# An adaLN block of a state-space layer and a channel mix: h rounded behind tanh, the dt product ahead of the output product, and the second norm's statistics over two tokens read alternately from PSUM

### What does this kernel compute?

```python
h = _layernorm(x) * (1 + ca) + sa
# attention part
u, gate = jnp.split(jnp.einsum('bld,ed->ble', h, W_in), 2, axis=-1)
b_t = jnp.einsum('bld,nd->bln', u, W_state)
dt_t = jnp.minimum(jax.nn.softplus(jnp.einsum('bld,nd->bln', u, W_dt) + b_dt), DT_MAX)
decay = jnp.clip(jnp.exp(-dt_t * rate), 0.0, 1.0)
# scan over the tokens: state = d_t * state + (1.0 - d_t) * bt
y = jnp.einsum('bln,dn->bld', hs, W_C)
z = y * jax.nn.silu(gate) + h * D
x = x + ga * jnp.einsum('bld,ed->ble', z, W_out)
# channel mix
h = _layernorm(x) * (1 + cb) + sb
xr = mu_r * h + (1.0 - mu_r) * h_prev      # h_prev: h of the token before
xk = mu_k * h + (1.0 - mu_k) * h_prev
r = jax.nn.sigmoid(jnp.einsum('btc,dc->btd', xr, W_r))
k_act = jnp.square(jax.nn.relu(jnp.einsum('btc,dc->btd', xk, W_k)))
x = x + gb * (r * jnp.einsum('btc,dc->btd', k_act, W_v))
```

### What was edited?

On TensorE the high part of the dt product of sequence a moves into the step before, between the value product and the output product; the dt low part then follows the first half of the key product; and the low part of the output product is no longer interleaved with the next step's key product, but follows the high part at once. On ScalarE h is rounded right behind tanh, both halves of z are rounded together, the state is rounded behind the square for `k_hi`, and the offsets move between the two roundings of xk. On VectorE `ln1_rows` stands between the two halves of mixing, the first residual ahead of the second one, and `clipped` ahead of `scaled`. On GpSimd `h_lo` is made around `z_lo`, one step earlier, and `ln1_rows` ahead of the second norm's scale. The statistics of the second norm use one instruction for two groups of 128 tokens, whose elements it reads alternately, so that each of its two result halves is one token's mean and sum of squares; the five small VectorE instructions go, and GpSimd forms the variance with one added instruction.

```diff
@@ -91,8 +91,8 @@
         scale_neg = sb("scale_neg", [P, CH, NB])
         rows1_d = nc.dram_tensor("rows1_spread", [NB, 2, T], F32).ap()
         RSTD, SHIFT = 0, 1
-        stats2 = sb("stats2", [P, 2, TT, 6])
-        mv2 = sb("mv2", [P, 2, 5, TT])
+        stats2 = sb("stats2", [P, 2, TT // 2, 6])
+        spread2 = sb("spread2", [P, 2, TT])
         rstd2 = sb("rstd2", [P, 2, TT])
         xn2 = sb("xn2", [P, TT, C])
         shift2 = sb("shift2", [P, TT])
...
@@ -135,6 +135,12 @@
         ps_n, ps_r = slot[2], slot[3]
 
 
+        def tokens2(k):
+            return stats2[:, k % 2].rearrange("p q (e s) -> p (q e) s", s=3)
+
+        def mean2(k):
+            return tokens2(k)[:, :, 1]
+
         def ps_o(k):
             return slot[1] if k < WHOLE else slot[3]
 
...
@@ -467,40 +473,28 @@
                         pe.wait_ge(done, d + 1)
                     half(k_out, wl_hi, MIX_K, xk_hi, 0, first=True)
                     half(k_out, wl_lo, MIX_K, xk_hi, 0)
-                if split(c):
-                    pe.wait_ge(zlo_ok[0], c - WHOLE + 1)
-                    half(o_out, wl_hi, OUT, z_lo, 0)
+                if live(b) and b > WHOLE:
+                    pe.wait_ge(hlo_ok[0], b)
+                    pe.wait_ge(hlo_ok[1], b)
+                    half(dt_out, wf_hi, 0, h_lo, 0)
+                    half(dt_out, wf_hi, 0, h_lo, 1, last=True).then_inc(dt_ps, 1)
+                    for i in range(CH):
+                        half(b_out, wf_hi, NS, h_hi, i, first=(i == 0))
+                        half(b_out, wf_lo, NS, h_hi, i)
                 if live(d) and d < LAST:
                     pe.wait_ge(xkhi_ok[1], d + 1)
                     half(k_out, wl_hi, MIX_K, xk_hi, 1)
                     if c == LAST:
                         token_stats(c)
                     half(k_out, wl_lo, MIX_K, xk_hi, 1)
-                if split(c):
-                    pe.wait_ge(zlo_ok[1], c - WHOLE + 1)
-                    half(o_out, wl_hi, OUT, z_lo, 1, last=True).then_inc(o_ps, 1)
+                if live(d) and d < LAST:
+                    for i in range(CH):
+                        pe.wait_ge(xklo_ok[i], d + 1)
+                        last = half(k_out, wl_hi, MIX_K, xk_lo, i, last=(i == CH - 1))
+                    last.then_inc(k_ps, 1)
                 if live(b) and b > WHOLE:
-                    pe.wait_ge(z_ok[0], b)
-                    pe.wait_ge(z_ok[1], b)
-                    pe.wait_ge(hhi_ok, b)
-                    for i in range(CH):
-                        half(dt_out, wf_hi, 0, h_hi, i, first=(i == 0))
-                        half(dt_out, wf_lo, 0, h_hi, i)
-                if live(d) and d < LAST:
-                    pe.wait_ge(xklo_ok[0], d + 1)
-                    half(k_out, wl_hi, MIX_K, xk_lo, 0)
-                if live(b) and b > WHOLE:
-                    for i in range(CH):
-                        half(b_out, wf_hi, NS, h_hi, i, first=(i == 0))
-                        half(b_out, wf_lo, NS, h_hi, i)
-                if live(d) and d < LAST:
-                    pe.wait_ge(xklo_ok[1], d + 1)
-                    half(k_out, wl_hi, MIX_K, xk_lo, 1, last=True).then_inc(k_ps, 1)
-                if live(b) and b > WHOLE:
-                    pe.wait_ge(hlo_ok[0], b)
-                    pe.wait_ge(hlo_ok[1], b)
-                    half(dt_out, wf_hi, 0, h_lo, 0)
-                    half(dt_out, wf_hi, 0, h_lo, 1, last=True).then_inc(dt_ps, 1)
+                    half(b_out, wf_hi, NS, h_lo, 0)
+                    half(b_out, wf_hi, NS, h_lo, 1, last=True).then_inc(b_ps, 1)
                 if 1 < c < LAST:
                     token_stats(c)
                 if live(d):
@@ -511,9 +505,6 @@
                         pe.wait_ge(tanh_ok, d)
                     half(r_out, wl_hi, MIX_R, xr_hi, 0, first=True)
                     half(r_out, wl_lo, MIX_R, xr_hi, 0)
-                if live(b) and b > WHOLE:
-                    half(b_out, wf_hi, NS, h_lo, 0)
-                    half(b_out, wf_hi, NS, h_lo, 1, last=True).then_inc(b_ps, 1)
                 if live(b) and b > WHOLE:
                     before(pe, relu_ok, b - 1)
                     gate_high(b)
@@ -604,6 +595,13 @@
                 if live(d) and d < LAST - 1:
                     pe.wait_ge(klo_ok[0], d + 1)
                     half(v_out(d), wl_hi, MIX_V, k_lo, 0)
+                if live(a) and a > WHOLE:
+                    pe.wait_ge(hhi_ok, a)
+                    pe.wait_ge(z_ok[0], a)
+                    pe.wait_ge(z_ok[1], a)
+                    for i in range(CH):
+                        half(dt_out, wf_hi, 0, h_hi, i, first=(i == 0))
+                        half(dt_out, wf_lo, 0, h_hi, i)
                 if live(b):
                     before(pe, tanh_ok, d + 1 if live(d) else 0)
                     if split(b):
@@ -622,6 +620,10 @@
                     pe.wait_ge(zhi_ok[1], b - WHOLE + 1)
                     half(o_out, wl_hi, OUT, z_hi, 1)
                     half(o_out, wl_lo, OUT, z_hi, 1)
+                    for i in range(CH):
+                        pe.wait_ge(zlo_ok[i], b - WHOLE + 1)
+                        last = half(o_out, wl_hi, OUT, z_lo, i, last=(i == CH - 1))
+                    last.then_inc(o_ps, 1)
                 elif live(b):
                     pe.wait_ge(z_ok[1], b + 1)
                     half(o_out, w_late, OUT, z, 1, last=True).then_inc(o_ps, 1)
...
@@ -767,26 +769,18 @@
 
             for s in STEPS:
                 a, b, c, d = s, s - 1, s - 2, s - 3
-                if split(c):
-                    act.wait_ge(z_ok[1], c + 1)
-                    nc.scalar.copy(z_hi[:, 1], z[:, 1]).then_inc(zhi_ok[1], 1)
                 if 0 < d < LAST:
                     rounded_xk(d, 0)
+                if live(a) and a > WHOLE + 1:
+                    offsets(a)
                 if 0 < d < LAST:
                     rounded_xk(d, 1)
-                if live(b) and b > WHOLE:
-                    rounded_h(b)
                 if live(d) and d > 0:
                     rounded_xr(d, 0)
+                    rounded_xr(d, 1)
                 if live(b) and b > WHOLE:
                     nc.scalar.preload_act_table_set("natural_log_exp_and_others")
-                if live(d) and d > 0:
-                    rounded_xr(d, 1)
-                if live(a) and a > WHOLE + 1:
-                    offsets(a)
-                if live(b):
-                    if b > WHOLE:
-                        exponential(b)
+                    exponential(b)
                 if live(d) and d < LAST:
                     act.wait_ge(k_ps, d + 1)
                     before(act, klo_ok[0], d)
@@ -796,8 +790,6 @@
                     if b > WHOLE:
                         decays(b)
                         nc.scalar.preload_act_table_set("silu_and_others")
-                if split_state(b) and b > WHOLE:
-                    rounded_state(b)
                 if live(d):
                     if d < LAST:
                         act.wait_ge(relu_ok, d + 1)
@@ -824,11 +816,13 @@
                             act.wait_ge(v_ps, d)
                             nc.scalar.activation(k_hi[:, i], k_act[:, i], ACT.Square).then_inc(khi_half_ok[i], 1)
                             nc.scalar.activation(k_act[:, i], k_act[:, i], ACT.Square).then_inc(half_k_ok[i], 1)
+                if split_state(b) and b > WHOLE:
+                    rounded_state(b)
+                if live(d) and c < LAST:
+                    nc.scalar.activation(k_act[:], k_act[:], ACT.Square).then_inc(kact_ok, 1)
                 if live(b):
                     if b > WHOLE:
                         gate_silu(b)
-                if live(d) and c < LAST:
-                    nc.scalar.activation(k_act[:], k_act[:], ACT.Square).then_inc(kact_ok, 1)
                 if live(d) and c < LAST:
                     gate(d)
                 if d == LAST:
@@ -841,6 +835,8 @@
                     nc.scalar.activation(r_gate[:, 1], ps_r[:, 1], ACT.Tanh, scale=0.5).then_inc(tanh_ok, 1)
                     act.wait_ge(x2_ok[1], d + 2)
                     act.dma_start(out_d[d, P:, quarter[1]], x2[:, d % 2, 1, quarter[1]]).then_inc(s_out[d % 2], 16)
+                if live(a) and a > WHOLE:
+                    rounded_h(a)
                 if live(c) and c < LAST:
                     act.wait_ge(t3_ps, c + 1)
                     before(act, xk_ok[0], c)
@@ -848,9 +844,10 @@
                     before(act, xr_ok[0], c)
                     previous(REC, 0, c).then_inc(prev_ok[0], 1)
                 if split(b):
-                    act.wait_ge(z_ok[0], b + 1)
                     before(act, o_ps, b)
-                    nc.scalar.copy(z_hi[:, 0], z[:, 0]).then_inc(zhi_ok[0], 1)
+                    for i in range(CH):
+                        act.wait_ge(z_ok[i], b + 1)
+                        nc.scalar.copy(z_hi[:, i], z[:, i]).then_inc(zhi_ok[i], 1)
                 if live(c) and c < LAST:
                     before(act, xr_ok[1], c)
```

(73 more changed lines are left out.)

### Where does the old version spend its time?

How to read it: one execution, slowest core, us unless ns; L and a number is a source line. 1 busy time by engine, 2 the same in 40 slices (tenths; PEclk the granted TensorE clock), 3 DMA queues, 4 the chain that set the end, 5 groups by cost and what they waited for, 6 DMA issues and landing times.

```text
span 363.1 us, 5298 instructions
## 1 busy us (share of the span) xinstructions
PE 350.8 (97%) x1576; PEld 260.0 (72%) x1576; DVE 319.0 (88%) x575; ACT 294.7 (81%) x396; POOL 273.8 (75%) x257
## 2 busy tenths in 40 slices
PE   8999898999999999999999999999999999999995
PEld 4667575776868777686868768687777768688754
DVE  3878899999998999989899999989999998968846
ACT  4677678889798888979898897979889797978484
POOL 2242659969797996979799797979879697776642
PEclk9999999999999999999999999999999999999999
DMA  8942330422424042241405124140403211010013
GB/s 285 405 174 58 116 116 2 143 89 61 173 58 175 3 149 84 68 166 58 173 8 179 49 84 149 58 176 17 158 0 108 68 58 60 1 60 1 0 59 117
DMA packets 18557, 36.01 MB, mean 99 GB/s; under 512 B 4960, under 2 KB 5728, under 8 KB 18400
## 3 DMA queue, kind: packets, MB, share of 16 engines
q1 hardware_dynamic: 17808, 35.19, 28.1%
q10 hardware_dynamic: 720, 0.48, 0.4%
HBM read 27.22 MB, written 8.44 MB: 98 GB/s over the span
## 4 chain that ended last, share of the span: by engine, by line
PE 43%; ACT 26%; DVE 20%; issue 7%; POOL 2%; DMA 1%; ACTq 0%; SPq 0%; DVEq 0%; POOLq 0%
PE slot L286 38%; ACT prev L660 10%; DVE stats L886 5%; DVE state L1002 4%; ACT k_hi L818 3%; ACT k_act L831 3%; ACT silu L714 3%; DVE slot L994 3%; DVE dt L989 2%; ACT dt L683 2%; ACT z_hi L772 2%; PE slot L300 1%; DMA w_in<-weights_in 1%; ACT r_gate L649 1%; PE slot L293 1%
## 5 line engine op out<-in xcount | busy, mean ns | idle before, releaser
L1172 POOL TENSOR_TENSOR xr_lo<-xr,xr_hi 128x512 fp32r<-128x512 f32 x32 | 54.0, 1690 | 0.2 <-ACT xr_hi L704 0.2
L660 ACT ACTIVATE prev<-slot,mod,mix_prev 128x512 f32<-128x512 f32 x64 | 46.3, 786 | 0.7 <-PE slot L601 0.3
L1172 POOL TENSOR_TENSOR xk_lo<-xk,xk_hi 128x512 fp32r<-128x512 f32 x30 | 38.3, 1295 | 8.3 <-ACT xk_hi L698 8.3
L286 PE MATMUL slot<-h_hi,wf_hi 128*128 128x512 f32 x120 | 43.8, 406 | 0.0
L1207 POOL TENSOR_TENSOR rstd<-mv,half_neg 128x4 f32<-128x4 f32 x16 | 16.1, 1006 | 36.7 <-DVE mv L901 36.7
L1172 POOL TENSOR_TENSOR k_lo<-k_act,k_hi 128x512 fp32r<-128x512 f32 x30 | 38.2, 1293 | 7.3 <-ACT k_act L867 4.2
L286 PE MATMUL slot<-h_hi,wf_lo 128*128 128x512 f32 x120 | 42.6, 395 | 0.0
L1226 POOL TENSOR_TENSOR h_lo<-h,h_hi 128x512 fp32r<-128x512 f32 x28 | 35.7, 1297 | 2.4 <-ACT h_hi L679 2.4
L286 PE MATMUL slot<-h_lo,wf_hi 128*128 128x512 f32 x120 | 35.0, 396 | 0.0
L1278 POOL TENSOR_TENSOR z_lo<-z,z_hi 128x512 fp32r<-128x512 f32 x26 | 33.6, 1296 | 0.8 <-ACT z_hi L772 0.6
L951 DVE TENSOR_SCALAR xn<-slot,mv,rstd 128x256 f32<-128x256 f32 x62 | 29.2, 532 | 0.0
(11 more groups left out here) (166 smaller groups left out, 1010.3 us busy)
## 6 DMA issues: line engine op xcount, KB each, us to landing
x_ch<-x_ch_in SPq DMA_DIRECT2D x16, 512.0 KB, 3.9
x_tok<-x_tok_in SPq DMA_DIRECT2D x15, 512.0 KB, 5.4
x_out<-wmod SPq DMA_DIRECT2D x15, 512.0 KB, 3.1
spread_rows<-rows_spread SPq DMA_DIRECT2D x13, 512.0 KB, 4.1
wmod<-wmod_in SPq DMA_DIRECT2D x1, 1024.0 KB, 8.8
w_in<-weights_in SPq DMA_DIRECT2D x1, 1024.0 KB, 11.5
w_in<-weights_in SPq DMA_DIRECT2D x1, 512.0 KB, 4.7
wmod<-wmod_in SPq DMA_DIRECT2D x1, 512.0 KB, 5.7
```

The source lines that it names most:

```text
L286: ins = nc.tensor.matmul(out, w[:, c, at + d * P:at + (d + 1) * P], x[:, c, :], start=first, stop=last)
L660: return nc.scalar.activation(prev[:, mix, i, 1:T + 1], ps_n[:, i, :], ACT.Identity, bias=mod_at(SHIFT2 + i, k), scale=mix_prev[:, mix, i, ...
L1172: nc.gpsimd.tensor_tensor(lo, x, hi.bitcast(F32), ALU.subtract).then_inc(done, 1)
```

### How fast was the old version?

| | |
|---|---|
| time, median of 3 runs | 364.83 us (364.75 to 367.57) |
| profiled execution, its own time | 364.98 us |
| its span | 363.1 us |
| PE (TensorE matmul) busy | 350.8 us, 97% |
| DVE (VectorE) busy | 319.0 us, 88% |
| ACT (ScalarE) busy | 294.7 us, 81% |
| POOL (GpSimd) busy | 273.8 us, 75% |
| granted TensorE clock | 1.00 in every stretch |
| chain that ended last, by engine | PE 43%, ACT 26%, DVE 20%, issue 7%, POOL 2%, DMA 1% |

### What was expected?

TensorE was taken to bound the steady stretch, with 1.0 us of hidden gaps per 21.0 us step. Filling them gives 20.1 us, plus 0.3 taken back 20.4; 0.6 us over twelve steps, 7.3 in all: 357.5 us, range 352.5 to 364.5.

### Faster or slower?

Change in run time: -2.2%.

| | before | after |
|---|---|---|
| time, median | 365.06 us (364.75 to 367.57, 4 runs) | 357.26 us (356.85 to 357.46, 4 runs) |
| ratio, 95% interval | | 0.9775 [0.9752, 0.9798] |
| span of the profiled execution | 363.1 us | 355.7 us |
| PE busy | 350.8 us, 97% | 343.8 us, 97% |
| DVE busy, instructions | 319.0 us, 575 | 311.1 us, 463 |

PE is 97% busy on both sides of a gain of 2.2%: the share says nothing of how tightly the matmuls follow each other. The Trainium skill, "Trainium Kernel Development and Optimization", Performance Expectations, calls matmul busy time a bad metric for the distance to roofline. This case agrees: the share stood still while the time fell.

A forecast was written before the change was run, and what follows sets the result against it.

The forecast's parts named there:

- TensorE's matmuls left about 1.0 us of hidden gaps in a step of 21.0 us: On TensorE in the steady stretch: 20.0 us of streaming in a 21.0 us step, so 1.0 us of hidden gaps.
- the gaps would be closed because the dt product stands between k_lo and z_hi: On TensorE: four dt matmuls (0.94 us) fill the wait for pieces delivered just in time; gaps filled, a step takes 20.1 us.
- dt would end 2 to 3 us earlier against the key product, and clip, decay and scan with it: dt ends after four more key matmuls, about 2 to 3 us earlier against the key product; clip, decay, scan run earlier.
- the statistics matter as 0.8 us of VectorE's load: On VectorE: five small instructions dropped from the statistics take about 0.8 us off a 19.62 us load.
- The step of 20.4 us, twelve times, with the ends as before: 20.1 us plus 0.3 for missed handovers; 0.6 us saved on each of twelve steps, 7.3 us in all, ends unchanged.
- GpSimd's added instruction costs 0.66 us: On GpSimd: one added small instruction like the existing 0.66 us one, raising its load from 18.14 to 18.8 us.
- The way to slower, z_lo pushed past z_hi by h_lo: h_hi ahead of prev, h_lo ahead of z_lo push z_lo1 1 us past z_hi; 369.6 us; slower by over 1%: 0.13.
- The range and the direction: Whole kernel: 352.5 to 364.5 us; faster by over 1% given 0.68, within 1% 0.19, slower by over 1% 0.13.

### Why the time was forecast rightly and its cause was not

The main cause is the shorter second norm's statistics on a ring of handovers. With the statistics changed alone and every order left as it was, the kernel took 357.44 us; with both, 357.26; with the orders alone, 367.75, against 365.55 for the kernel before beside them. The statistics alone bring as much as the whole change; the orders add nothing to it that can be measured in the time, and by themselves they cost half a per cent. The profiles show that the orders do two things that cancel (the start of a loop step is the first matmul of its value product):

| us | first looped step starts at | 13 steps from there | from there to the end | steady step |
|---|---|---|---|---|
| before | 59.10 | 273.95 | 30.05 | 21.01 |
| orders alone | 62.00 | 273.99 | 30.01 | 21.06 |
| statistics alone | 58.43 | 267.07 | 29.90 | 20.43 |
| both, the change | 61.25 | 264.57 | 29.88 | 20.28 |
| both, GpSimd's row statistics late in the first looped step | 58.63 | 265.23 | 29.84 | 20.28 |

On top of the short statistics the orders shorten a step by another 0.15 us, and they start the loop 2.8 us later. With the old statistics they shorten nothing, and the late start alone is left.

- **That TensorE's matmuls left about 1.0 us of hidden gaps in a step of 21.0 us** held. Streaming was estimated at 20.0 us a step; with the change a step takes 20.28 us, and the one wait of matmuls that recurs in its profile is of 0.17 to 0.19 us.
- **That the gaps would be closed because the dt product stands between k_lo and z_hi** was the step that failed. The gap of 0.29 us at z_hi was read as ScalarE and GpSimd being just in time, while z_hi was late because the whole ring was 21.0 us long: dt product, exp (ScalarE), clip, statistics, drive (the scan's input) and scan (VectorE), ScalarE's queue, z_hi. With the orders alone, the moved dt product among them, a step took 21.06 us. In the kernel before the stretch from exp to drive took 3.53 us; with the statistics changed alone it took 2.91, 0.62 less, and a step became 0.58 us shorter. The moved dt product is worth 0.33 us a step within the new orders and with the short statistics (361.65 us with it put behind the output product).
- **That dt would end 2 to 3 us earlier against the key product, and clip, decay and scan with it** held for dt and hardly for the scan. On TensorE dt ends 2.80 us ahead of the key product, where before it ended 0.45 us behind it. But exp has to wait for ScalarE's table load (through at 213.83 us), and begins 1.73 us ahead of relu on the key product (213.85 and 215.58), where before it began 0.59 us ahead (197.91 and 198.50). The drive begins 2.56 us behind relu's start instead of 3.08, so only 0.52 us earlier: it stands behind the statistics, which now wait 0.66 us for the transposed x1.
- **That the statistics matter as 0.8 us of VectorE's load** was the wrong account for the right number. Taking 0.9 us of work from VectorE elsewhere, by row statistics on 64 of 512 elements, left the kernel at 365.42 us: it stood ahead of a wait of 0.70 us for exp. 0.35 us of it came back as a longer scaling, and the other 0.6 gave nothing. What counts is that the dropped work stood between clip and drive. This position is read from the chain of waits, and that run excludes the load by itself. Five small instructions put ahead of the clip didn't test the position, as a collision with GpSimd made them 1.7 us long; there the stretch from exp to drive and the step both went back to what they had been (3.49 and 21.01 us).
- **The step of 20.4 us, twelve times, with the ends as before**, was summed as 7.3 us saved, though twelve times 0.6 are 7.2. The step came out at 20.28 us: twelve such steps gave 8.92 us and the longer one ahead of them (21.76 to 21.30) another 0.46. The start did not stay as before and took 2.15 us back: in the first looped step GpSimd does the row statistics ahead of xr_lo, TensorE idles 2.71 us and then runs at a granted clock of 0.50 for 2.5 us. With that one call put back behind xr_lo the span fell by another 2.0 us. So two errors of the sum cancelled, which is luck: 7.3 us was forecast, the spans differ by 7.4.
- **That GpSimd's added instruction costs 0.66 us** was too much: it took 0.19.
- **The way to slower, z_lo pushed past z_hi by h_lo**, did not come about. In the step shown z_lo was through at 209.81 us, and its matmuls were due at 210.28, behind those of z_hi.
- The range and the direction held. They held because the gaps were counted rightly, not because their owner was known: for the orders alone the same reasoning gave 358 to 360 us, and 367.75 were measured.

Why 0.9 us less on VectorE gave 0.6 a step: once the statistics were short enough, the drive waited for the decay, which ScalarE makes from ln and exp behind relu (0.27 us of waiting in a step). Why a step of the kernel before couldn't be shortened on ScalarE: with the state rounded behind the square, ScalarE's way from scan to z_hi was shorter, and the kernel took 364.51 us against 365.28 beside it. The chain then goes GpSimd's way, through state_lo, row statistics and k_lo, which is as long: 7.67 us from the drive to the first k_lo matmul, 7.66 in the kernel before. The segment that both ways share, from dt to scan, is the one that paid.

What the new orders brought with them and the prediction didn't count: both kernels with them have a ring through drive, xn, h, prev and z, and h runs beside GpSimd's k_lo there. The two h of a step take 2.71 us in the changed kernel and 2.56 with the orders alone, against 1.53 in the kernel before.

What stays open: how much each of the three VectorE orders is worth; how much of a step the longer h costs, as no run had the new orders without it; and what the orders gain in time with the start of the loop mended. There the profiled span was 353.7 us, against 355.7 as changed and 355.4 with the statistics alone, but the runs, with a median of 356.02 us, reach to 357.60.

### What carries over to other kernels?

When the busiest engine has gaps that repeat in every step, follow the chain of waits from one step's event to the same event in the next; if the pieces of other engines close that ring at the length of the step, look for a cut in the segment that all ways back share: here 0.62 us there paid 0.58 us a step, while a cut beside the ring paid nothing and one in a single branch of two equally long ones 0.3% of the time. Change a bundle's parts alone before crediting any of them. And compare the first step of a loop apart from the steady ones: an order that suits the steady step cost about 2 us there.

### What did the runs show of the hardware?

A VectorE instruction with both operands in SBUF took many times its own time while GpSimd subtracted two SBUF tiles. A `tensor_tensor` of 128 x 4 took 1.24 us and ended with GpSimd's `xr_lo`, where the like of it takes 0.17 us with GpSimd idle. With the change, the same thing happens to larger ones. The first line is from the kernel before, the other two from the changed one:

```profile
205.24 1.53 DVE L945 SCALAR_TENSOR_TENSOR h<-xn,scale_root,offset 128x512 f32<-128x512 f32 x2
...
201.53 2.71 DVE L923 SCALAR_TENSOR_TENSOR h<-xn,scale_root,offset 128x512 f32<-128x512 f32 x2
...
201.97 3.43 POOL L1155 TENSOR_TENSOR k_lo<-k_act,k_hi 128x512 fp32r<-128x512 f32 x2
```

Before, the two `h` took 1.53 us and the two `k_lo` 2.55; here both are longer, by 1.18 and 0.88 us. By the Trainium skill, "SBUF — State Buffer", SBUF: two separate sides, a GpSimd instruction that reads SBUF and a VectorE instruction with two SBUF inputs take one port pair in turn, each for a whole instruction, and the other blocks. These durations agree with it, for an instruction of four elements too.

Reading two tokens alternately from PSUM costs the statistics nothing: 1.29 us for two instructions of 512 elements against 1.41 for four of 256, and 1.28 for two that read as many from SBUF in order.
